# Deviations spread by TensorE at two seams of a fused five-stage kernel, and a rewritten soft router

### Which function is being tuned?

```
h = tok(x)                                   # 32 x 512 tokens, 64 features
h = h + neighbourhood_attn(layernorm(h))     # 8 heads, window of 31, dilation 2
h = h + mixture_of_experts(layernorm(h))     # 8 experts, top 2
h = h + decayed_attn(layernorm(h))
z = layernorm(h)                             # (z - mean) / sqrt(var + eps)
w = softmax(mean(z, axis=0) @ Wr + br)       # one weight per token place and expert
y = relu(bn(relu(bn(z @ W1)) @ W2)) @ Wo + bo
h = h + sum over experts of w * y
```

### What does the change do?

At the tokenizer's end, TensorE multiplies the deviations' rows of pairs 0 and 1 by a constant of zeros and ones (`near_first`), and VectorE multiplies the result, straight from PSUM, into `z`; the spreads by memory begin at pair 2. For the first pair alone, GpSimd masks two heads' keys and VectorE the other two. The first window of values is multiplied and fetched ahead of the first scores. In the soft router the last four pairs are spread by TensorE as well (`near`), without the write to memory; the weights are turned in four transposes of 32 columns per expert pair instead of sixteen of repeated columns, and widened by four 32-row matmuls; the bias term comes from a small matrix computed beforehand (`shift`). The first two swapped tiles of the experts' stage are fetched at the router's start. The constants grow by 294 columns.

```diff
+    near, near_first = np.zeros((4, 32, 2, D)), np.zeros((4, 32, 2, D))
+    for b in range(2):
+        near[:, 2 * LAST + b, b, :] = near_first[:, b, b, :] = 1.0
+    c["near"], c["near_first"] = near.reshape(128, 128), near_first.reshape(128, 128)
+    c["half_of"] = np.zeros((128, 38))
+    c["half_of"][0:D, 6] = c["half_of"][D:, 7] = 1.0
...
+NEAR = 2
...
-    return 32 * (NP // 4 * stage + p // 4 + 1)
+    return 32 * (NP // 4 * stage + p // 4 + (p % 4 >= NEAR))
...
             token_variance(LAST)
+            te.wait_ge(s.n_rstd, quad(0, LAST))
+            for p in range(NEAR):
+                rows = slice(32 * p, 32 * p + 32)
+                mm = nc.tensor.matmul(p_m[p][:], const(s, "near_first")[rows, :], s.rstd[rows, 0, :], start=True, stop=True, skip_group_check=True)
+            mm.then_inc(s_near, 1)
             nc.tensor.matmul(p_z[1][:, 0, :], house, s.f1_w1[:].rearrange("p e d -> p (e d)"), start=True, stop=True, skip_group_check=True).then_inc(s_x, 1)
...
             ve.wait_ge(s_x, 4)
             v.tensor_scalar(s.moe_w1[:].rearrange("p e d -> p (e d)"), p_z[0][:, 1, :], kept, None, ALU.mult).then_inc(s_fetched, 1)
+            ve.wait_ge(s_near, 1)
+            for p in range(NEAR):
+                v.tensor_tensor(row(s.z, p), p_m[p][:], row(s.h, p), ALU.mult).then_inc(s.n_z, 1)
             ve.wait_ge(s_x, 5)
             v.tensor_scalar(s.f1_w1[:].rearrange("p e d -> p (e d)"), p_z[1][:, 0, :], kept, None, ALU.mult).then_inc(s_fetched, 1)
...
-                for h in range(HL):
+                for h in range(HL if j > 0 else HL // 2):
                     ins = nc.gpsimd.tensor_tensor(kblk[j % 2][:, h, :, :], kk[j % 2][:],
                                                   const(s, "headmask")[:, h:h + 1].unsqueeze(2).broadcast_to([128, 2, TG]), ALU.mult)
                 ins.then_inc(s_blk, 1)
...
             def before(at):
                 if at.n < NP // 2:
                     for p in (2 * at.n, 2 * at.n + 1):
-                        pool.wait_ge(s.n_bc[p % 4], spread_done(0, p))
-                        scaled(nc.gpsimd, s, p).then_inc(s.n_z, 1)
+                        if p >= NEAR:
+                            pool.wait_ge(s.n_bc[p % 4], spread_done(0, p))
+                            scaled(nc.gpsimd, s, p).then_inc(s.n_z, 1)
...
-            for p in range(NP):
+            for p in range(NEAR, NP):
...
+            def first_values(at):
+                if at.n == 0:
+                    window_values(at)
+
             def even_values(at):
-                if at.k == 0:
+                if at.k == 0 and at.n > 0:
...
+                    if j == 0:
+                        te.wait_ge(s_first, 1)
...
-            unrolled(TURNS, 2, (4, scores), (4, even_values), (6, queries),
+            unrolled(TURNS, 2, (4, scores), (4, even_values), (6, queries), (5, first_values),
...
-            unrolled(TURNS, 2, (4, fetch_even_values), (6, fetch_queries), (3, fetch(1)), (4, exponential(0)),
+            unrolled(TURNS, 2, (4, fetch_even_values), (6, fetch_queries), (5, fetch_first_values), (3, fetch(1)), (4, exponential(0)),
...
             give_credits(ve, s_max, s_diff, s_rden, s_on, s_h)
+            ve.wait_ge(s_kd, done(0))
+            for h in range(HL // 2, HL):
+                ins = nc.vector.tensor_tensor(kblk[0][:, h, :, :], kk[0][:], const(s, "headmask")[:, h:h + 1].unsqueeze(2).broadcast_to([128, 2, TG]), ALU.mult)
+            ins.then_inc(s_first, 1)
...
             normal(NP - 5)
-            sp.wait_ge(s.n_rstd, quad(3, LAST))
-            hop(sp, s, 3, LAST)
...
-        wide_w, sums = sb("wide", [128, 4, NE, D]), sb("sums", [128, T])
-        ps = [ctx.enter_context(nc.psum_tensor(f"sr_p{k}", [128, 4, 128], F32)) for k in range(6)]
-        p_sums = ctx.enter_context(nc.psum_tensor("sr_psums", [128, T], F32))
...
+        copies, by_expert, shift, sums = sb("copies", [128, 4, EP, 32]), sb("by_expert", [128, T]), sb("shift", [32, 128]), sb("sums", [128, T])
...
-            sp.wait_ge(s.n_hop[LAST], hop_done(3, LAST))
-            for p in ENDS:
-                sp.wait_ge(s.n_z, nth(3, p - 4))
-                spread(sp, s, 3, p, LAST)
+            for p in range(2):
+                fetch_swapped(sp, s, p)
 
         @block.gpsimd
         def _(pool):
-            for p in ENDS[0::2]:
-                pool.wait_ge(s.n_bc[p % 4], spread_done(3, p))
-                scaled(nc.gpsimd, s, p).then_inc(s_z, 1)
+            nc.gpsimd.memset(copies[:], 0.0).then_inc(s_zero, 1)
 
         @block.tensor
         def _(te):
+            for j in range(4):
+                mm = nc.tensor.matmul(p_wide[j][:], const(s, "near")[group(j), :], s.rstd[group(j), LAST, :], start=True, stop=True, skip_group_check=True)
+            mm.then_inc(s_near, 1)
+
+            def sums_of(p):
+                return nc.tensor.matmul(p_sums[group(p % 4), :], s.f1_wr, row(s.z, p), start=(p < 4), stop=(p >= ENDS[0]), skip_group_check=True)
+
+            for p in range(ENDS[0]):
+                sums_of(p)
             nc.tensor.matmul(p_scale[:], const(s, "mean128"), s.bn_diag[:].rearrange("p e n -> p (e n)"), start=True, stop=True).then_inc(s_scale, 1)
-            for p in range(NP):
-                if p == ENDS[0]:
-                    te.wait_ge(s_z, 4)
-                mm = nc.tensor.matmul(p_sums[32 * (p % 4):32 * (p % 4) + 32, :], s.f1_wr, row(s.z, p), start=(p < 4), stop=(p >= NP - 4),
-                                      skip_group_check=True)
-            mm.then_inc(s_p, 1)
-            te.wait_ge(s_a, 1)
+            at = CONST_AT["half_of"][0] + 6
+            for ep in range(EP):
+                mm = nc.tensor.matmul(p_shift[0:32, 0:128], s.const[:, at - 2 * ep:at - 2 * ep + 32], s.f1_wdup[:, ep, :, :].rearrange("p a b -> p (a b)"),
+                                      start=(ep == 0), stop=(ep == EP - 1), skip_group_check=True)
+            mm.then_inc(s_shift, 1)
+            te.wait_ge(s_z, 4)
+            for p in ENDS:
+                mm = sums_of(p)
+            mm.then_inc(s_sums, 1)
+            te.wait_ge(s_summed, 1)
             for c in range(4):
-                nc.tensor.matmul(ps[0][:, c, 0:NE], sums[:, c * 128:c * 128 + 128], const(s, "route_mean"), start=True, stop=True).then_inc(s_p, 1)
-            te.wait_ge(s_v, 7)
+                mm = nc.tensor.matmul(p_small[:, NE * c:NE * c + NE], sums[:, c * 128:c * 128 + 128], const(s, "route_mean"), start=True, stop=True, skip_group_check=True)
+            mm.then_inc(s_logits, 1)
+            te.wait_ge(s_copies, 1)
+            for c in range(4):
+                mm = nc.tensor.transpose(p_sums[:, c * 128:c * 128 + 128], copies[:, c, :, :].rearrange("p j n -> p (j n)"), const(s, "ident"))
+            mm.then_inc(s_turned, 1)
+            te.wait_ge(s_by_expert, 1)
+            pick = const(s, "pick").rearrange("p (s e n) -> p s e n", s=2, e=EP)
             for ep in range(EP):
-                for c in range(4):
-                    nc.tensor.matmul(ps[1 + ep][:, c, :], wide_w[:, c, 2 * ep:2 * ep + 2, :].rearrange("p a b -> p (a b)"), const(s, "ident"),
-                                     start=True, stop=True).then_inc(s_p, 1)
-            for ep in range(EP):
-                te.wait_ge(s_a, ep + 3)
-                nc.tensor.matmul(ps[5][:].rearrange("p a b -> p (a b)"), s.f1_wdup[:, ep, :, :].rearrange("p a b -> p (a b)"), s.f1_w[:, ep, :],
-                                 start=(ep == 0), stop=(ep == EP - 1)).then_inc(s_p, 1)
+                mm = nc.tensor.matmul(p_wide[ep][:], pick[group(ep), ep % 2, ep, :], by_expert[group(ep), :], start=True, stop=True, skip_group_check=True)
+            mm.then_inc(s_wide, 1)
+            te.wait_ge(s_shift, 2)
+            nc.tensor.matmul(p_shift[:], shift[:], by_expert[0:32, :], start=True, stop=True, skip_group_check=True).then_inc(s_shifted, 1)
 
         @block.scalar
         def _(sc):
             sc.preload_act_table_set("natural_log_exp_and_others")
-            sc.wait_ge(s_p, 1)
-            nc.scalar.activation(sums[:], p_sums[:], ACT.Copy).then_inc(s_a, 1)
-            sc.wait_ge(s_v, 3)
-            nc.scalar.activation(w[:], logits[:], ACT.Exp).then_inc(s_a, 1)
-            for ep in range(EP):
-                sc.wait_ge(s_p, 5 + 4 * (ep + 1))
-                nc.scalar.activation(s.f1_w[:, ep, :], ps[1 + ep][:].rearrange("p a b -> p (a b)"), ACT.Copy).then_inc(s_a, 1)
-            sc.wait_ge(s_p, 25)
-            nc.scalar.activation(s.f1_r, ps[5][:].rearrange("p a b -> p (a b)"), ACT.Copy).then_inc(s_a, 1)
+            sc.wait_ge(s_shift, 1)
+            nc.scalar.activation(shift[:], p_shift[0:32, 0:128], ACT.Copy).then_inc(s_shift, 1)
+            sc.wait_ge(s_sums, 1)
+            nc.scalar.activation(sums[:], p_sums[:], ACT.Copy).then_inc(s_summed, 1)
+            sc.wait_ge(s_link, 3)
+            nc.scalar.activation(w[:], logits[:], ACT.Exp).then_inc(s_exp, 1)
+            sc.wait_ge(s_turned, 1)
```

(71 more changed lines are left out.)

### What does the profiler show before the change?

How to read it: one execution, slowest core, us unless ns; L and a number is a source line. 1 busy time by engine, 2 the same in 40 slices (tenths; PEclk the granted TensorE clock), 3 DMA queues, 4 the chain that set the end, 5 groups by cost and what they waited for, 6 DMA issues and landing times. The chain is left out here.

```text
span 910.7 us, 29818 instructions
## 1 busy us (share of the span) xinstructions
PE 803.7 (88%) x13088; PEld 418.5 (46%) x13088; DVE 575.3 (63%) x844; ACT 477.2 (52%) x657; POOL 308.3 (34%) x297
## 2 busy tenths in 40 slices
PE   4888599999989989669999799699985799999996
PEld 2232277766767767413333233376661333333332
DVE  5536277767766766446777955477662067777776
ACT  2244277777676776436565656322221355555553
POOL 4135553633543432212443455374543520000000
PEclk9999699999999999959999999999996699999998
DMA  4210310001001002010000210153321111111111
GB/s 104 21 28 2 128 49 29 4 5 61 4 4 62 5 4 62 3 59 1 1 1 2 87 53 1 34 153 95 105 71 58 23 36 48 48 47 48 47 48 36
DMA packets 39778, 38.12 MB, mean 42 GB/s; under 512 B 21025, under 2 KB 25282, under 8 KB 39650
## 3 DMA queue, kind: packets, MB, share of 16 engines
q1 hardware_dynamic: 38578, 34.35, 13.6%
q10 hardware_dynamic: 1072, 1.86, 0.6%
HBM read 20.21 MB, written 7.60 MB: 31 GB/s over the span
## 5 line engine op out<-in xcount | busy, mean ns | idle before, releaser
L2016 ACT ACTIVATE se_a<-se_p,cols 128x512 f32<-128x512 f32 x128 | 92.6, 774 | 77.9 <-PE se_p L1969 77.9
L1175 DVE TENSOR_REDUCE na_rowmax<-na_ps 128x16 f32<-128x1024 f32 x64 | 78.1, 1220 | 76.8 <-PE na_ps L1051 76.8
L2036 DVE SCALAR_TENSOR_TENSOR se_a<-se_p,cols,z 128x1024 f32<-128x1024 f32 x64 | 82.2, 1284 | 62.6 <-PE se_p L1979 62.6
L911 POOL TENSOR_TENSOR z<-na_k,const 128x512 f32<-128x512 f32 x64 | 64.5, 1039 | 143.4 <-ACT na_k L1115 143.4
L1417 ACT ACTIVATE z<-me_p,cols 128x512 f32<-128x512 f32 x128 | 81.0, 684 | 57.7 <-PE me_p L1356 53.0
L1549 DVE TENSOR_TENSOR me_gw<-me_pc,z 128x1024 f32<-128x1024 f32 x64 | 78.3, 1223 | 46.4 <-PE me_pc L1368 38.3
L481 POOL TENSOR_TENSOR n_sq<-h 128x512 f32<-128x512 f32 x64 | 68.3, 1073 | 93.3 <-DVE h L833 42.6
L1384 PE MATMUL me_py<-me_gw,w_out 64*64 64x512 f32 x512 | 89.0, 602 | 0.5 <-DVE me_gw L1549 0.5
L1356 PE MATMUL me_p<-z,moe_w 64*64 64x512 f32 x512 | 83.3, 625 | 6.0 <-ACT z L1417 5.8
L516 POOL TENSOR_TENSOR z<-h,n_bc 128x512 f32<-128x512 f32 x62 | 78.8, 1283 | 28.5 <-DMA n_bc<-n_spread 28.3
L1178 DVE TENSOR_TENSOR z<-na_ps,na_rowmax 128x1024 f32<-128x1024 f32 x64 | 78.4, 1225 | 2.2
(11 more groups left out here) (292 smaller groups left out, 1349.1 us busy)
## 6 DMA issues: line engine op xcount, KB each, us to landing
n_bc<-n_spread SPq DMA_DIRECT2D x128, 128.0 KB, 3.0
z<-z SPq DMA_DIRECT2D x32, 128.0 KB, 2.6
se_zswap<-z SPq DMA_DIRECT2D x32, 128.0 KB, 2.3
out<-se_rows SPq DMA_DIRECT2D x16, 256.0 KB, 2.1
n_spread<-n_rstd SPq DMA_DIRECT2D x13, 256.0 KB, 2.0
const<-in_const ACTq DMA_DIRECT2D x1, 967.0 KB, 7.1
const<-in_const ACTq DMA_DIRECT2D x1, 562.0 KB, 4.0
f_w<-in_L_ffn_W SPq DMA_DIRECT2D x4, 128.0 KB
```

The lines of the kernel that those rows point to most:

```text
L1175: nc.vector.tensor_reduce(rowmax[b][:], scored, AX, ALU.max).then_inc(s_max, 1)
L2016: nc.scalar.activation(a1[at.k % 2][:, e2, :], hidden(at.n, e2)[:], ACT.Relu, scale=col(s, "f1_g1", 2 * ep + e2), bias=col(s, "f1_be1", 2 ...
L2036: nc.vector.scalar_tensor_tensor(out=a2[at.k % 2][:], in0=p_2[:], scalar=col(s, "f1_be2", ep), in1=s.f1_w[:, ep, :].unsqueeze(1).broadcast ...
```

### How fast was the old version?

| what | value |
|---|---|
| time, median of 3 (lowest to highest) | 911.46 us (909.13 to 914.23) |
| the profiled execution's own time | 912.51 us |
| its span | 910.7 us |
| TensorE busy | 803.7 us (88%) |
| VectorE busy | 575.3 us (63%) |
| ScalarE busy | 477.2 us (52%) |
| GpSimd busy | 308.3 us (34%) |
| mean granted TensorE clock | 0.95 |

### What did the forecast say?

The prediction took TensorE (88% busy) to bound the kernel, with the change acting at two seams where it idles: 911.5 − 2.5 (first seam) − 10 (second) = 899 us, range 893 to 905.

### Faster or slower?

Run time went down by 1.3%.

| | before | after |
|---|---|---|
| median, same comparison (lowest to highest, 4 runs each) | 911.72 us (909.13 to 914.23) | 899.63 us (898.19 to 900.99) |
| the profiled execution's own time, and its span | 912.51, 910.7 us | 898.19, 896.4 us |
| TensorE, VectorE busy | 803.7, 575.3 us | 798.0, 580.2 us |
| packets moved; written to memory | 39,778; 7.60 MB | 38,673; 7.34 MB |
| mean granted TensorE clock | 0.950 | 0.959 |

The ratio is 0.9867, with a 95% interval of 0.9835 to 0.9900: faster by 12.1 us. The prediction said 899.

A forecast was written before the change was run, and what follows sets the result against it.

The forecast's parts named there:

- its other term: Tokenizer's end to the first attention scores: scores at about 102.6 us instead of 105.2, gain 2.5 us.
- a shorter way to the sums: Soft router: TensorE spreads the last deviations instead of memory, so the last sums end at about 697.5 to 699.5 us, before 699.28.
- short transposes and matmuls: Soft router after the sums: four transposes in 0.9 to 1.7 us, sixteen took 6.42; two short matmul steps and two copies follow.
- a fetch already done: Start of the experts: the swapped tile is already there, where TensorE had idled 4.26 us until it landed.
- The four 32-row matmuls: Spread of deviations by TensorE in the router: run side by side, 1.14 us at full clock, about 2 at the low clock.
- The first seam: Tokenizer's deviations to first attention scores: keys some 3 us earlier, scores at about 102.6 us instead of 105.2, gain 2.5 us.
- The step that was too strong: At both places where TensorE idles, each microsecond by which the next stage starts earlier should reach the kernel's end.
- the second seam: Last deviations to first expert matmul, through the router: 31.9 us before, matmul then at 707 to 711.5 us, gain about 10.
- The values ahead of the scores: First attention turn: they fill a wait, but VectorE's chain sets the period, so nothing was counted for them.

### Why was the prediction right?

**The main cause.** The time fell from 911.72 to 899.63 us mostly because the soft router, where TensorE waits on a chain of small steps, became 9.75 us shorter. Between the last layer norm's deviations and the first expert matmul the profile before has 31.9 us and the profile after 22.1. With only this part of the change, and the tokenizer's end as before, the kernel took 901.55 us against 909.40 us beside it (ratio 0.9905, interval 0.9875 to 0.9934): 8.7 of the 12.1 us by the ratio (6.0 to 11.4). From the last deviations to the end of the span the profile before took 223.6 us and the one after 214.5, so the shorter seam does reach the end. The prediction gave this seam 10 us. That the sum of both seams came within 1 us of the measured time is in part luck, since its other term is not shown to reach the end (below).

**Which step of the router.** The prediction counted a shorter way to the sums, short transposes and matmuls, and a fetch already done. Its bounds held: sums 10.4 to 12.4 us after the deviations (measured 10.96, before 12.18), four transposes 0.9 to 1.7 us (1.11), first expert matmul 19.9 to 24.4 us after the deviations (22.1). From the sums' end to the next block the kernel before took 16.4 us and the one after 10.4; these 6.0 us are the largest piece. With sixteen transposes and the bias matmuls put back this stretch grew again by 4.8 us. The fetch at the router's start brings 2.5 us: with it put back into the experts' stage, the first matmul began 3.29 us after the block's start instead of 0.80. The write to memory that TensorE's spread replaces is the smallest, 1.2 us between before and after: with it put back the sums ended 1.5 us later and the first expert matmul 2.2 us later. TensorE had other matmuls to do during the trip in any case; in the kernel before it idled only 2.75 us ahead of the last sums. These sizes rest on one profile each. The medians of the three kernels (905.69, 903.16 and 902.37 us) lie further above 899.63 than that, and in their profiles most of the difference came ahead of the router, where the code is the same.

**The pieces do not simply add.** TensorE's clock couples them. In the kernel after, TensorE was busy for 5.95 of the 11 us ahead of the first expert matmul, and the first 9 us of the experts ran at a granted clock of 0.50. With the old, longer widening it was busy for 9.32 of those 11 us, came into the experts at 1.00, and needed 6.3 us to the first output matmul instead of 9.4. The first expert matmuls took 1.98 to 1.99 us in all six profiled kernels with the new widening and 1.09 us in this one. A shorter chain thus gave back some 3 us behind it. The prediction had taken the first expert matmul's start as the whole effect, which was right here only because the kernel before also entered the experts at the lower clock (9.1 us to its first output matmul).

**The four 32-row matmuls** that spread the deviations were taken to run side by side, and did: 2.09 us for four of 512 columns at the lower clock, where one 128-row matmul of 512 columns took 2.05 us in the kernel before. The Trainium skill, "TensorEngine Tiling (Array Packing)", section "Key Properties", states that different tiles can execute in parallel; the trace agrees with these two numbers.

**The first seam** was given 2.5 us: scores at 102.6 us instead of 105.2, with the first spread by memory delayed to 94.2 us by the later end of the tokenizer, and pairs 2 and 3 still ahead of the keys on GpSimd. The spread was issued at 94.12 us and pairs 2 and 3 did stand ahead. Scores came at 103.60 us, 1.6 us earlier than before in that profile, and 2.4 to 2.5 us earlier, counted from the deviations, in three other profiles with the same code up to there. The first keys' matmul took 2.04 us in the one, at the lower clock, and 1.10 to 1.21 us in the three. GpSimd also lost time that the prediction had not counted: scaling the second of its two pairs took 1.77 us instead of 1.26, with VectorE's masking at the same time. In those three profiles the two pairs took 3.12 to 3.17 us, and 2.63 us where VectorE masked nothing.

**Neither half of the first seam does it alone.** With the keys split but the first pairs spread by memory, scores came 14.6 us after the deviations, before 15.0; with TensorE's spread and all four heads on GpSimd, 13.9; with both, 12.5 to 13.4. At the thirteenth turn of the attention's loop (a turn takes some 8 us) both halves alone were behind: 114.8 us after the deviations, with the old seam 113.5 and 113.6. When the keys come late, both engines mask at the same time and slow each other (2.93 us for GpSimd's two heads instead of 2.03). The Trainium skill, "SBUF — State Buffer", section "Who interferes with whom", states that a VectorE instruction with two SBUF inputs contends with a GpSimd instruction that reads SBUF; that is the case of these masks, and the trace agrees with 2.93 against 2.03 us.

**The step that was too strong.** The prediction said that each microsecond by which a stage starts earlier should reach the end. At the second seam that is what the totals show, within their intervals. At the first it was not seen to hold: the thirteenth turn's scores start 113.5 and 113.6 us after the deviations in the two profiles with the old seam, and 112.6 to 113.3 us in four with the new one, so only 0.2 to 1.0 us are left of 1.6 to 2.5. The kernel after took 0.7 us more for its fourth turn (8.28 against 7.58 us) and 0.6 us more for its fifth (9.54 against 8.93), with TensorE pausing 0.55 and 0.70 us there while it waited for nothing that the profile shows. What sets these pauses was not tried. From the first deviations to the last, the two profiles with the old seam took 596.9 and 593.7 us and the four with the new one 591.6, 596.6, 596.8 and 599.3. The kernels with the first seam whole and undone differ by 0.4% in ratio (0.9867 and 0.9905), with overlapping intervals. So it is not shown that the first seam gains in the end. It may even cost something further on: of the five profiled kernels with TensorE's spread at this seam four had a granted clock of 0.96 to 0.97 between 580 and 680 us, in the decayed attention, where the one after and the three with the spread by memory had 1.00. Whether the seam brings this about was not tried.

**What was wrong in the reasons and not in the time.** The values ahead of the scores were counted as nothing. They fill a wait where the keys' masking ends late (101.24 to 103.21 us, scores at 103.60), but with the keys split and the spread by memory they stood in the scores' way until 105.20 us, though the masks were done at 104.46. The code makes them wait for the fetch of the queries, and they started 0.10 us behind its end in both profiles, so their effect depends on when the queries are fetched.

### What carries over to other kernels?

In a seam between stages, list the chain from the last result of the one to the first matmul of the next and shorten its longest steps; here these were the sixteen transposes and the matmuls behind them, not the trip through memory that stood first. A transfer that the next stage needs can be issued a stage earlier whenever its buffer is free: here the first matmul came 2.5 us sooner after its block's start. Undo the parts of a combined change one by one, and compare intervals inside the seam, because the same code upstream reached the seam up to 7 us apart. Add up what the undone parts cost, too: four medians that together took back some 22 us of a gain of 12.1 are no prices.

### What did the runs show of the hardware that was not expected?

- The same instructions up to the last deviations took 681.9, 687.5, 687.9 and 689.2 us in four profiled executions. The granted clock of one stretch of the decayed attention was 1.00 in the first and 0.96 to 0.97 in the others.
- A shorter chain can cost behind it: with a stretch of transposes and matmuls that was 4.8 us longer ahead of them, TensorE ran the experts' first 8 us at a granted clock of 1.00, and with the shorter one the first 9 us at 0.50.
- A block waited for the slowest engine of the block before it. The router began 1.4 us after the last deviations in the kernel after, 0.31 us after GpSimd had scaled its last pair; with the swapped tiles fetched late it began 0.6 us after them, and GpSimd had again finished 0.31 us earlier. The router's first matmuls need only the deviations.
- Where VectorE and GpSimd masked keys at the same time, a head took 1.48 us on GpSimd instead of 1.02, and 1.52 and 1.74 us on VectorE, where the shortest in the kernel after took 0.68.
